# x weights of the sampling stage in four pieces, px in three slots, and a reordered last pass

## What was changed

Each third that VectorE writes is cut into two halves, and one of the four pieces is put in front of each tile (with three tiles, two in front of the last). The counts that TensorE, GpSimd and the DMA queue wait for follow. `ab` gets a third slot, so px is spread three groups ahead. In the last pass the c norms run a tile further ahead, in pieces, and the gate work is cut into pieces between the experts.

```diff
-        ab = sb("ab", [KH, 2, P * TB])
+        ab = sb("ab", [KH, 3, P * TB])
...
-                if u >= 2 and k < 2:
-                    sp.wait_ge(s_hx, 2 * (u - 2) + k + 1)
-                elif u >= 2:
-                    sp.wait_ge(s_hxa, u - 1)
+                if u >= 3 and k < 2:
+                    sp.wait_ge(s_hx, 4 * (u - 3) + 2 * k + 2)
+                elif u >= 3:
+                    sp.wait_ge(s_hxa, u - 2)
...
-                        pe.wait_ge(s_hx, 2 * (t * G + g) + p // 3 + 1)
+                        pe.wait_ge(s_hx, 4 * (t * G + g) + 2 * (p // 3) + 2)
...
             def x_weights(u, k):
 
+                half_x_weights(u, k, 0)
+                half_x_weights(u, k, 1)
+
+            def half_x_weights(u, k, part):
+
                 dve.wait_ge(s_ab, 3 * u + k + 1)
-                V.tensor_scalar(third(hx, u, k), third(ab, u, k), 1.0, 0.0, ALU.subtract, ALU.min).then_inc(s_hx, 1)
+                n = 3 * block_tokens(u // G) // 2
+                at = slice(part * n, (part + 1) * n)
+                V.tensor_scalar(third(hx, u, k)[:, at], third(ab, u, k)[:, at], 1.0, 0.0, ALU.subtract, ALU.min).then_inc(s_hx, 1)
...
-                        second = 2 if tiles(t) > 3 else 1
-                        if l in (0, second) and t * G + g + 1 < GROUPS:
-                            x_weights(t * G + g + 1, min(l, 1))
+                        for piece in ((l,) if tiles(t) > 3 or l < 2 else (2, 3)):
+                            if t * G + g + 1 < GROUPS:
+                                half_x_weights(t * G + g + 1, piece // 2, piece % 2)
...
             def after_x_weights(u, k):
-                pool.wait_ge(s_hx, min(2 * (u + 1) + k + 1, 2 * GROUPS))
+                pool.wait_ge(s_hx, min(4 * (u + 1) + 2 * k + 2, 4 * GROUPS))
...
-        T_AT, L_AT, O_AT, W_AT = 0, 1, 4, 5
+        T_AT, L_AT, O_AT, W_AT = 7, 0, 4, 5
...
             for c in range(NTB + 1):
                 for e in range(E):
-                    if e == 0 and 1 <= c + 2 < NTB:
-                        if c + 2 >= NTB - 1:
-                            dve.wait_ge(s_at, 3 * NG)
-                        norm_first("c", c + 2)
-                    if e == 1 and 1 <= c + 2 < NTB:
-                        norm_second("c", c + 2)
-                    if e == 1 and c + 1 < NTB:
-                        gate_first(c + 1)
+                    if e == 0 and c + 1 < NTB:
+                        shifted_logits(c + 1)
                     if e == 3 and c + 1 < NTB:
                         gate_second(c + 1)
                     if e == 6 and c >= 1:
                         finish(c - 1)
                     if 0 <= c < NTB:
                         gated(c * E + e)
+                    if e == 0 and c + 1 < NTB:
+                        ranks(c + 1)
+                    if e == 1 and c + 1 < NTB:
+                        selection(c + 1)
+                    if e == 3 and c + 3 < NTB:
+                        centred("c", c + 3)
+                    if e == 4 and c + 3 < NTB:
+                        norm_variance("c", c + 3)
+                    if e == 6 and c + 3 < NTB:
+                        norm_second("c", c + 3)
```

More of the change, by code:

```diff
@@ L277, in conv_stage @@
         s_xs = sem("px_stored")
-        s_sp = [[sem(f"px_spread{i}_{k}") for k in range(3)] for i in range(2)]
+        s_sp = [[sem(f"px_spread{i}_{k}") for k in range(3)] for i in range(3)]
         s_store = tokens_in.samp_stored
@@ L341, in third @@
         def third(v, u, k):
-            return v[:, u % 2, 3 * k * TB:3 * (k * TB + block_tokens(u // G))]
+            return v[:, u % v.shape[1], 3 * k * TB:3 * (k * TB + block_tokens(u // G))]
         GROUPS = NBLK * G
@@ L404, in spread @@
                 n = block_tokens(pb)
-                if k == 0 and (g == 0 or u == 1):
+                if k == 0 and (g == 0 or u in (1, 2)):
                     sp.wait_ge(s_xs, 16 * (pb + 1))
-                if u >= 2 and k < 2:
-                    sp.wait_ge(s_hx, 2 * (u - 2) + k + 1)
-                elif u >= 2:
-                    sp.wait_ge(s_hxa, u - 1)
+                if u >= 3 and k < 2:
+                    sp.wait_ge(s_hx, 4 * (u - 3) + 2 * k + 2)
+                elif u >= 3:
+                    sp.wait_ge(s_hxa, u - 2)
                 first = g % 8 * P + 3 * k
                 src = px_dram[pb, g // 8:g // 8 + 1, first * n:(first + 3) * n]
-                sp.dma_start(third(ab, u, k), src.to_broadcast([KH, 3 * n])).then_inc(s_sp[u % 2][k], 16)
+                sp.dma_start(third(ab, u, k), src.to_broadcast([KH, 3 * n])).then_inc(s_sp[u % 3][k], 16)
             store_px(0)
-            for u in range(2):
+            for u in range(3):
                 for k in range(3):
@@ L429, in _ @@
                 t, g = divmod(u, G)
-                for k in range(3 if u + 2 < GROUPS else 0):
-                    spread(u + 2, k)
+                for k in range(3 if u + 3 < GROUPS else 0):
+                    spread(u + 3, k)
                 if g == 9 and t + 1 < NBLK:
@@ L444, in _ @@
                 sp.wait_ge(s_x[i], 32)
+            for i in range(3):
                 for k in range(3):
-                    sp.wait_ge(s_sp[i][k], 16 * GROUPS // 2)
+                    sp.wait_ge(s_sp[i][k], 16 * ((GROUPS - i + 2) // 3))
             sp.wait_ge(s_xs, 16 * NBLK)
@@ L623, in dx_abs @@
             def dx_abs(u, k):
-                act.wait_ge(s_sp[u % 2][k], 16 * (u // 2 + 1))
+                act.wait_ge(s_sp[u % 3][k], 16 * (u // 3 + 1))
                 v = third(ab, u, k)
@@ L1352, in c_transposes @@
                 for j in range(pairs(c)):
-                    v = xn[:, c % 2, 2 * j:2 * j + halves(c)].rearrange("p l c -> p (l c)")
+                    v = xn[:, c % 3, 2 * j:2 * j + halves(c)].rearrange("p l c -> p (l c)")
                     i = mm(misc[0:halves(c) * C, j * TP:(j + 1) * TP], v, ident[:])
@@ L1444, in _ @@
             permute(NG - 1)
+            c_transposes(1)
             for c in range(NTB + 1):
@@ L1449, in _ @@
                         hidden(c, e // 2)
-                    if e == T_AT and c + 1 < NTB:
-                        c_transposes(c + 1)
+                    if e == T_AT and c + 2 < NTB:
+                        c_transposes(c + 2)
                     if e == L_AT and c + 1 < NTB:
@@ L1581, in _ @@
                         hidden_gelu(c * E + e)
-                    if e == T_AT and c + 1 < NTB:
-                        c_copy(c + 1)
+                    if c == 0 and e == 1:
+                        c_copy(1)
+                    if e == T_AT and c + 2 < NTB:
+                        c_copy(c + 2)
                     if e == 2 and c >= 1:
                         moe_copy(c - 1)
-                    if e == 3 and c + 1 < NTB:
+                    if e == 2 and c + 1 < NTB:
                         gate_exp(c + 1)
@@ L1598, in norm_first, with centred @@
             def norm_first(kind, b):
+                centred(kind, b)
+                norm_variance(kind, b)
+            def centred(kind, b):
                 k, n = norm_number(kind, b), columns(b)
@@ L1608, in norm_first, with norm_variance @@
                 V.scalar_tensor_tensor(xc[:, p, 0:n], over_c(stat[:, p, 0, 0:n]), -1.0 / C, v, ALU.mult, ALU.add).then_inc(s_ln, 1)
+            def norm_variance(kind, b):
+                k, n = norm_number(kind, b), columns(b)
+                s, p = k * LNS, k % 2
                 dve.wait_ge(s_ln, s + 2)
@@ L1627, in norm_second @@
                 else:
-                    slot_of = b % 2
-                    wait(dve, s_tc, b - 1)
-                    if b < 2:
+                    slot_of = b % 3
+                    wait(dve, s_tc, b - 2)
+                    if b < 3:
                         dve.wait_ge(s_tn, NTB)
@@ L1694, in attend, with by_expert, shifted_logits @@
                 V.tensor_tensor(u[0:m, first:first + n], u[0:m, first:first + n], att[0:m, 0:n], ALU.add).then_inc(s_at, 1)
-            def gate_first(c):
+            def by_expert(v):
+                return v.rearrange("p (l e) f -> p l e f", e=E)
+            def shifted_logits(c):
                 s, n, p = c * GATES, columns(c), c % 2
                 logits = gr[:, 0:n]
[L1700 to L1705, removed]
                 dve.wait_ge(s_gt, c + 1)
@@ L1713, in gate_first, with ranks, selection @@
                 V.tensor_tensor(gl[:, p, 0:n], logits, gm[:, 0:n].unsqueeze(2).to_broadcast([TP, n, E]), ALU.subtract).then_inc(s_g, 1)
+            def ranks(c):
+                s, n, p = c * GATES, columns(c), c % 2
+                other = gl[:, p, 0:n].unsqueeze(2).to_broadcast([TP, n, E, E])
+                own = gl[:, p, 0:n].rearrange("p l e -> p (l e)").unsqueeze(2).to_broadcast([TP, n * E, E]).rearrange("p (l e) f -> p l e f", e=E)
                 dve.wait_ge(s_g, s + 2)
-                V.tensor_tensor(by4(g_gt[:, 0:n * E]), other, own, ALU.is_gt).then_inc(s_g, 1)
```

(18 more changed lines are left out.)

## The program it belongs to

```python
y = x + dcnv3(layer_norm(x, ln1_g, ln1_b), ...)   # 16 groups, 9 taps, bilinear samples at learnt offsets, softmax mask
h = gelu(layer_norm(y, ln2_g, ln2_b) @ fc1_w.T + fc1_b)
t = y + (h @ fc2_w.T + fc2_b)
Q, K, V = (n @ W.T + b for each)                  # n = ln_t(t)
t = t + einsum("btij,btj->bti", softmax(einsum("bti,btj->btij", Q, K) / 8), V)
probs = softmax(xf @ gate_w + gate_b)             # xf = ln_t(t); the two best of 8 experts
out = t + sum over e of cw[:, e] * (gelu(xf @ W1[e] + b1[e]) @ W2[e] + b2[e])
```

## Baseline

| | |
|---|---|
| time, median of 3 runs | 1290.94 us (1290.52 to 1292.14) |
| profiled execution | 1289.34 us; span of its slowest core 1287.6 us |
| TensorE busy | 1172.9 us (91%) |
| VectorE busy | 1136.0 us (88%) |
| ScalarE busy | 1035.9 us (80%) |
| GpSimd busy | 721.0 us (56%) |
| VectorE waiting for filled `t_ps` (L860) | 34.7 us |
| ScalarE waiting for spread px (L627) | 73.3 us |

### Its profile

The page is one execution under the profiler, slowest core; times in us unless marked ns, Lnnn a source line. Parts: engine busy times, 40 slices in busy tenths (PEclk is TensorE's granted clock), DMA queues, the critical chain, the costliest instruction groups (busy, mean ns, idle before and its releaser), DMA issues. The chain is left out here.

```text
span 1287.6 us, 26008 instructions; the slowest of 8 cores (1276.2 to 1287.6 us)
## 1 busy us (share of the span) xinstructions
PE 1172.9 (91%) x9169; PEld 974.0 (76%) x9169; DVE 1136.0 (88%) x4090; ACT 1035.9 (80%) x1090; POOL 721.0 (56%) x867
## 2 busy tenths in 40 slices
PE   5899899898999899899999999999988999987897
PEld 3888889888989899898989898999976433323343
DVE  7699999999999999999999999999977587887674
ACT  3898898898898989989898889989933677764564
POOL 2899988978889784455545455555544133331000
PEclk9999999999999999999999999999988699998898
DMA  1989899898999899898999899999910000002344
GB/s 39 225 219 213 228 250 233 224 234 214 228 246 232 224 227 239 224 230 230 237 227 227 191 235 240 222 242 252 259 41 2 1 1 2 1 1 67 123 155 147
DMA packets 67995, 226.31 MB, mean 176 GB/s; under 512 B 24193, under 2 KB 26331, under 8 KB 67859
## 3 DMA queue, kind: packets, MB, share of 16 engines
q1 hardware_dynamic: 67864, 224.64, 69.3%
HBM read 221.09 MB, written 3.53 MB: 174 GB/s over the span
## 5 line engine op out<-in xcount | busy, mean ns | idle before, releaser
L516 PE MATMUL t_ps<-tab,hx 112*124 112x116 f32 (+1 forms) x7200 | 827.0, 275 | 57.1 <-DVE acc L860 53.8
L516 PEld LDWEIGHTS t_ps<-tab,hx 112*124 112x124 f32 (+1 forms) x7200 | 806.8, 190 | 85.7 <-DVE acc L860 70.0
L860 DVE CUSTOM_DVE_ANT_0 t_ps<-t_ps,hy 124x261 f32<-124x261 f32 (+1 forms) x1600 | 635.6, 461 | 36.1 <-PE t_ps L516 34.7
L627 ACT ACTIVATE ab<-ab,hat_bias 112x1488 f32<-112x1488 f32 (+1 forms) x336 | 461.8, 1406 | 73.9 <-DMA ab<-px_dram 73.3
L903 POOL TENSOR_TENSOR dy<-iota_y,py 128x522 f32<-128x522 f32 x224 | 221.3, 988 | 256.2 <-DVE hx L812 255.6
L860 DVE DVE_READ_ACCUMULATOR2_ANT acc<- 124x1 f32 (+1 forms) x1600 | 222.9, 139 | 0.0
L812 DVE TENSOR_SCALAR hx<-ab 112x1488 f32<-112x1488 f32 (+1 forms) x224 | 209.7, 936 | 7.2 <-POOL hy L927 5.7
L927 POOL TENSOR_TENSOR hy<-dy,mask 128x522 f32<-128x522 f32 x224 | 212.9, 971 | 2.8 <-DVE hx L812 2.2
L635 ACT ACTIVATE hx<-ab 112x1488 f32<-112x1488 f32 (+1 forms) x112 | 146.5, 1308 | 0.0
L1465 ACT ACTIVATE e<-s_ps 128x1024 f32<-128x1024 f32 x98 | 95.0, 1021 | 39.1 <-PE s_ps L1221 39.0
L621 ACT ACTIVATE dy<-dy 128x1044 f32<-128x1044 f32 (+1 forms) x112 | 109.9, 981 | 3.6
(11 more groups left out here) (163 smaller groups left out, 858.0 us busy)
## 6 DMA issues: line engine op xcount, KB each, us to landing
ab<-px_dram SPq DMA_DIRECT2D x192, 651.0 KB, 8.0
ab<-px_dram SPq DMA_DIRECT2D x144, 504.0 KB, 7.3
gates<-g_dram SPq DMA_DIRECT2D x28, 512.0 KB, 7.1
px_dram<-px_raw SPq DMA_DIRECT2D x4, 279.0 KB
x_in<-in_x_dram SPq DMA_DIRECT2D x6, 128.0 KB, 9.9
s_in<-samp_dram SPq DMA_DIRECT2D x6, 128.0 KB, 9.5
out_dram<-o_sb SPq DMA_DIRECT2D x6, 128.0 KB, 7.0
px_dram<-px_raw SPq DMA_DIRECT2D x3, 216.0 KB
```

The source lines that it names most:

```text
L516: i = nc.tensor.matmul(t_ps[0:m, n % 2, p, 0:YC], hx[:, g % 2, first:first + m], tab[:, g * YC:(g + 1) * YC], start=True, stop=True)
L627: nc.scalar.activation(v, v, ACT.Abs, bias=hat_bias[:, 0:1]).then_inc(s_ab, 1)
L860: i = V.tensor_tensor_reduce(out=tv, in0=tv, in1=hy[0:m, g % 2, l], scale=1.0, scalar=0.0, op0=ALU.mult, op1=ALU.add, accum_out=acc[0:m, g ...
```

## Expected

The prediction took a nearly slackless VectorE–GpSimd loop to bound the sampling stage, with VectorE, TensorE, ScalarE and DMA queues over 90% busy. It summed 1290.9 + 83 + 31 − 8 = 1397 us, range 1360 to 1425.

## On the chip

New time over old: 1.1007, so slower.

The change makes the kernel slower: 1420.85 us median of 10 runs (1418.67 to 1428.87), against 1290.73 us for the kernel before in the same job, a ratio of 1.1007 (95% interval 1.0972 to 1.1043). The loss lies in the sampling stage.

A forecast was written before the change was run, and what follows sets the result against it.

The forecast's parts named there:

- VectorE would stand in each group for GpSimd: Sampling stage: only one tile, 1.51 us, hides about 3.2 us of GpSimd work, so VectorE waits 1.7 us per four-tile group.
- The three-tile groups: Sampling stage, 48 groups: 2.4 us of GpSimd work behind one tile, wait 0.9 us; 7.15 against 6.49 us, +31 us.
- The four-tile groups: Sampling stage, 64 groups: tiles 6.2 us, pieces 2.0 us and the wait make 9.9 us against 8.6, +83 us.
- A piece was put at 0.5 us: VectorE's x weights in the sampling stage: four pieces at about 0.5 us each, 2.0 us per four-tile group.
- the forecast's faster outcome: Sampling stage: GpSimd stays hidden, VectorE's 35 us tile wait disappears, 224 instructions cost 16 us; 1264 us, faster 0.05.
- The third slot: px in the sampling stage: its third slot only feeds ScalarE earlier, which nobody waits for; no term in the sum.
- The last pass: Last pass: moving the norm out of the gate weights' way starts them some 1.5 us earlier a pass, −8 us.

## Afterwards

### Why the prediction was right, and by how much its terms were off

The main cause of the loss: the last piece of the x weights stands in front of the last tile of a group, GpSimd is let go only behind it, and its 3.1 us of work for the next group then has one tile of 1.5 us to hide behind in place of two. VectorE, which needs that work, waits. With GpSimd let go one tile earlier and everything else of the change kept, the time fell from 1420.85 to 1337.99 us, 83 of the 130 us lost. Moving that place alone in the kernel before brought 91.5 us of waiting for the y weights, 5.7 before, and 1482 us. What the earlier release leaves goes with the cut itself and with pieces that run beside GpSimd's work, below.

- That VectorE would stand in each group for GpSimd held: 95.2 us in all. Four-tile groups at full clock show 1.6 us of it where 1.7 was forecast, three-tile ones 0.79 us where 0.9 was.
- The three-tile groups, forecast at +31 us, measured +32 on core 5 (326 us in the kernel before, 358 after) and +27 on core 0.
- The four-tile groups are the term that was mis-sized: +83 us was forecast for the 64 of them, +107 measured on core 0 (573 us before, 680 after) and +117 on core 5 (573 and 690). The mean group before was 8.95 us, longer than the 8.6 read from one, since 24 of the 64 also hold position and mask work for the next block. On core 0 the 40 without it took 8.5 us before; after, 29 of them ran at full clock and took 10.1 us, where 9.9 was forecast, and 11 saw a lower clock and took 11.1. From such means over all 64, an estimate for core 0: +91 us had the clock stayed full, and 17 us for the lower clock.
- The lower clock is what the forecast left out: TensorE stands when VectorE does, and in some of the groups its clock then fell. In one of 10.9 us with a granted clock of 0.84 the four tiles were filled in 9.74 us where 8.2 are usual at full clock, and VectorE waited for tiles. In the 29 groups at full clock it did not wait for tiles at all, where it had waited 0.37 us a group before. The Trainium skill's page "TensorE: Matmul & The Clock Gate", section "What's actually happening", says that TensorE's clock is gated by how busy it has been; the trace agrees, with 1.00 in the whole stage before and 0.92 to 0.98 in long windows after on six cores. With GpSimd let go earlier the clock was back at 0.99 to 1.00 in the stage. Cores 4 and 5 fell to 0.86 in one such window, with a steady 0.81 in it; why these two, no run shows.
- A piece was put at 0.5 us; the mean is 0.64 us for the long form and 0.50 for the short, where 0.4 was meant. One that meets nothing on GpSimd takes 0.54 and 0.45 us; 73 of the 256 long ones take 0.7 to 1.2 us, most of them beside GpSimd's taps. The forecast did not see that VectorE and GpSimd hold each other up there. With each third cut in two at its old place, the kernel took 1317.0 us, 1.0211 times the kernel before: the cutting costs 27 us there, where the forecast's faster outcome, below, allowed 16 us, a figure that no trace stood behind.
- The third slot feeds ScalarE, which nobody waits for: its wait for px fell from 73.3 to 2.1 us and no run shows a gain from it. It was not run by itself. ScalarE was read as over 90% busy throughout; in two windows of the stage it was 89%, and nothing in the sum rests on that.
- The last pass, forecast at −8 us, gave −6 when its change was made alone (1282.94 against 1288.83 us). That the gate weights come earlier is not shown to be the way: VectorE's wait for them stayed, 17.6 us against 19.3, but TensorE's weight load waited 6.1 us for gated rows where it had waited 16.0.
- The way to a faster kernel, GpSimd's work hidden and VectorE without waits at 1264 us, was not there: with GpSimd let go early the waits went, and 1338 us was measured, since the pieces met GpSimd's products with the mask. Only without these products did the kernel reach 1271.7 us.

The total, 1397 us forecast and 1420.85 measured, is short by 24 us and lies 4 us inside the range. The four-tile term alone is short by 24 us on core 0 and by 34 on core 5. The range had room for it; the lower clock and the longer pieces behind it were not foreseen.

### What to carry to other kernels

Where one engine's work lets another go and later waits for it, count the loop around both before moving either end: here one tile of 1.5 us later turned 0.17 us of slack into 1.6 us of wait in a four-tile group. The place of such a wait also settles what runs side by side: in the kernel before GpSimd's products ran beside VectorE's tile steps, which took 0.44 to 0.47 us with or without them; let go early in the changed kernel they ran beside pieces of the x weights, and the pieces took 71 us longer than in the same kernel with the products left out. Cutting a step into even pieces pays only if there is a gap for each piece, and each cut has its own price.

### What the runs showed of the hardware that was not expected

A piece of 112x744 on VectorE took 0.54 us alone and 1.15 us against a GpSimd product, and it lengthened two of these from 2.09 to 2.39 us. VectorE's tile steps did not lengthen beside such products. Its position and mask work shows both: an operation of 72x992 on one input grew from a mean of 0.67 to 1.38 us and one of 128x576 on two inputs from 0.88 to 1.15, while a reduction of 128x576 stayed at 0.75; that GpSimd's moved work is the reason was not tested. The cores of one program did not lose the same: between 540 and 780 us cores 4 and 5 were granted a clock of 0.86 and core 3 one of 0.96, and the spans of cores 5 and 3 were 1424.5 and 1412.9 us. From 700 to 775 us cores 4 and 5 stood at 0.81 throughout; four-tile groups of core 5 with the same pieces took 9.7 us at 1.00 and 10.1 at 0.81. The second third of the x weights, moved whole in front of the last tile in the kernel before, cost more than the change with its pieces, 1482 against 1421 us, though VectorE's wait for `hy` was the same 91.5 and 95.2 us: the wait for tiles is 75 us longer, 123.8 against 49.0, the uncut x weights are shorter, 209.6 against 256.0, and 6 us of the difference are the last pass.
